# One fused network on one core: a feed-forward's second product moved into the next normalisation, and the waits of an expert stage's last stores moved to one engine

## The diff under test

The second products of a text encoder layer leave the layer's second stage and become the `source` of the next `layernorm` stage, which is the first of the next layer or the closing one. In the two-chunk form of that stage, the products of the second half of the columns are interleaved with the normalisation of the first half. The bias `b2` is copied to a place of its own by ScalarE, since the layer's vectors are now fetched at that stage's start. The last four stores of the expert stage signal a semaphore of their own, which GpSimd waits for at the start of `combine`, not at the end of the expert stage. The numbers of filler products change in five places.

```diff
@@ layernorm, TensorE
-            if source:
+            if source and source.landed:
+                pe.wait_ge(*source.landed)
+            if source and n_ch == 2:
+                source_products(0)
+                source_products(1, (0,))
+                mean(pe, 0)
+                source_products(1, (1,))
+                variance(pe, 0)
+                keep_warm(nc, m, 7, 1)
+                mean(pe, 1)
+                keep_warm(nc, m, 7, 1)
+                spread_out(pe, 0)
+                keep_warm(nc, m, 7, 2)
+                variance(pe, 1)
+                keep_warm(nc, m, 7, 2)
+                spread_out(pe, 1)
+            elif source:
@@ layernorm, SyncE
+                if at_once:
+                    at_once(sp)
@@ layernorm, ScalarE (source form: square, shift(0) before the last deviation)
                     if gamma and c == last:
+                        if vectors:
+                            act.wait_ge(*vectors)
                         shift(0)
                     deviation(c)
@@ layernorm, VectorE
+            if source and n_ch == 2:
+                add_source(0)
+                centre(0)
+                add_source(1)
+                invert(0)
+                centre(1)
+                scale(0)
+                invert(1)
+                scale(1)
@@ text_encoder
+    def second(landed):
+        return Source(full(hid), lambda k, j: w2[:, k, j * P:j * P + P], 8, add_to(nc, m, x, lambda j: b2[:, j:j + 1]),
+                      landed)
         layernorm(nc, m, full(x), full(xn), halves, lambda k: lv("ln1_s", k), lambda k: lv("ln1_b", k), work=work,
-                  vectors=landed("layer_vectors"), ahead=first_ahead,
+                  vectors=landed("layer_vectors"), ahead=first_ahead, source=None if first else second(
+                      (m.landed["down"], layer * 16 * len(FETCHED["down"]))),
+                  at_once=None if first else lambda sp: fetch_layer(sp, m, d, "layer_vectors", layer),
+        def up_drain(j, o, n, acc, link):
+            if j == 0 and o == 0:
+                nc.scalar.copy(b2, m.lvec[:, L["b2"]:L["b2"] + KD])
+            return nc.scalar.activation(hid[:, j, o:o + n], acc, ACT.Gelu, bias=lv("b1", j))
...
-                      landed("up"), hidden=hid, second_w=lambda k, j: w2[:, k, j * P:j * P + P],
-                      second_drain=add_to(nc, m, x, lambda j: lv("b2", j)), second_landed=landed("down"),
+                      up_drain, landed("up"),
...
-              lambda k: m.v("lnf_s", k), lambda k: m.v("lnf_b", k), fold=TEXT, work=work)
+              lambda k: m.v("lnf_s", k), lambda k: m.v("lnf_b", k), fold=TEXT, work=work,
+              source=second((m.landed["down"], LAYERS * 16 * len(FETCHED["down"]))))
@@ route (first mixture)
-                keep_warm(nc, m, 4, 88)
+                keep_warm(nc, m, 4, 82)
@@ the stage that makes the expert table
-            keep_warm(nc, m, 6, 34)
+            keep_warm(nc, m, 6, 40)
@@ expert stage, GpSimd
-            last = all_rounds(pool, step, ROUND)
-            for r in range(ROUND):
-                pool.wait_ge(stored[r], last * 16 + 16)
+            all_rounds(pool, step, ROUND)
@@ expert stage, ScalarE (the last four stores)
-                    store(n, (r - 1) % ROUND)
+                    store(n, (r - 1) % ROUND, m.last_stored if until == ROUND and r else stored[(r - 1) % ROUND])
...
-            store(value(last, 0, ROUND - 1), ROUND - 1)
+            store(value(last, 0, ROUND - 1), ROUND - 1, m.last_stored)
@@ combine, GpSimd
+            pool.wait_ge(m.last_stored, 4 * 16)
             for n in range(4 * NWIDE_T):
@@ combine, TensorE (turn_sum)
+                if t >= 5:
+                    keep_warm(nc, m, 6, 14 if t < 8 else 9)
                 pe.wait_ge(weighed, 4 * (t + 1))
@@ last attention, TensorE
+                if 1 <= b <= 3:
+                    keep_warm(nc, m, LAST_T, 6)
                 pe.wait_ge(q_out_ready, b + 1)
...
-                    keep_warm(nc, m, LAST_T, 7 if b else 40)
+                    keep_warm(nc, m, LAST_T, 7 if b else 24)
```

More of the change, by code:

```diff
@@ L50 @@
 GATHER_SEM = 109
-SEMS = 24
+SEMS = 28
 SEM0 = 110
@@ L178, with __init__ @@
 class Source:
-    def __init__(self, src, w, n_in, drain):
-        self.src, self.w, self.n_in, self.drain = src, w, n_in, drain
+    def __init__(self, src, w, n_in, drain, landed=None):
+        self.src, self.w, self.n_in, self.drain, self.landed = src, w, n_in, drain, landed
 def keep_warm(nc, m, bank, products):
@@ L191, in layernorm @@
 def layernorm(nc, m, src, dst, chunks, gamma=None, beta=None, fold=None, work=None, ahead=None, vectors=None,
-              then=None, behind=None, twice=False, beside=None, source=None, spread_first=False):
+              then=None, behind=None, twice=False, beside=None, source=None, spread_first=False, at_once=None):
     cen, sq = work or (m.s1, m.s2)
@@ L259, in spread_out, with source_products @@
             spread(inv[c], spread_at(c)).then_inc(spread_ready, 1)
-        def source_products(c):
+        def source_products(c, js=range(KD)):
             o, n = chunks[c]
-            for j in range(KD):
+            for j in js:
                 for k in range(source.n_in):
@@ L370, in _ @@
                 behind[1](pe, normed, *behind_sems)
-        if ahead or (then and then.behind):
+        if at_once or ahead or (then and then.behind):
             @block.sync
             def _(sp):
+                if at_once:
+                    at_once(sp)
                 if source:
@@ L552, in setup @@
     m.pairs = nc.dram_tensor("pairs", (N, 8), F32).ap()
+    m.last_stored = nc.alloc_semaphore("last_stored", num=GATHER_SEM + 57)
     m.pairs_landed = nc.alloc_semaphore("pairs_landed", num=GATHER_SEM + 59)
@@ L559, in setup @@
     m.eps = nc.alloc_sbuf_tensor("eps", [P, 2], F32)
+    m.b2 = nc.alloc_sbuf_tensor("b2", [P, KD], F32)
     m.scrap = nc.alloc_sbuf_tensor("scrap", [P, 1], F32)
@@ L765, in text_encoder, with encoder_layer @@
     lv = lambda name, k: m.lvec[:, L[name] + k:L[name] + k + 1]
-    chunks = [(0, nt)]
-    def encoder_layer(layer, first_ahead, last=False):
+    b2 = m.b2[:, :]
+    def second(landed):
+        return Source(full(hid), lambda k, j: w2[:, k, j * P:j * P + P], 8, add_to(nc, m, x, lambda j: b2[:, j:j + 1]),
+                      landed)
+    def encoder_layer(layer, first_ahead, first=False, last=False):
         def landed(name):
@@ L814, in encoder_layer @@
                       lambda k, j: w1[:, k, j * P:j * P + P], 8,
-                      lambda j, o, n, acc, link: nc.scalar.activation(hid[:, j, o:o + n], acc, ACT.Gelu,
-                                                                      bias=lv("b1", j)),
-                      landed("up"), hidden=hid, second_w=lambda k, j: w2[:, k, j * P:j * P + P],
-                      second_drain=add_to(nc, m, x, lambda j: lv("b2", j)), second_landed=landed("down"),
+                      up_drain, landed("up"),
                       behind=None if last else lambda sp: fetch_layer(sp, m, d, "up", layer + 1)))
@@ L822, in ahead @@
         def ahead(sp):
-            fetch_layer(sp, m, d, "layer_vectors", layer)
             fetch_layer(sp, m, d, "down", layer)
         return ahead
-    encoder_layer(0, lambda sp: fetch_scan(sp, m, d))
+    encoder_layer(0, lambda sp: fetch_scan(sp, m, d), first=True)
     with nc.Fori(1, LAYERS - 1) as layer:
         encoder_layer(layer, start_ahead(layer))
-    encoder_layer(LAYERS - 1, start_ahead(LAYERS - 1), True)
+    encoder_layer(LAYERS - 1, start_ahead(LAYERS - 1), last=True)
     h4 = m.h[:, :, :].rearrange("p k (b t) -> p k b t", t=SEQ)
     layernorm(nc, m, full(x), lambda k, o, n: h4[:, k, o // TEXT:(o + n) // TEXT, 1 + PATCHES:SEQ], halves,
-              lambda k: m.v("lnf_s", k), lambda k: m.v("lnf_b", k), fold=TEXT, work=work)
+              lambda k: m.v("lnf_s", k), lambda k: m.v("lnf_b", k), fold=TEXT, work=work,
+              source=second((m.landed["down"], LAYERS * 16 * len(FETCHED["down"]))))
 def pieces(base, n):
@@ L1674, in _, with store @@
         def _(act):
-            def store(n, r):
+            def store(n, r, done):
                 at = n * P if isinstance(n, int) else act.snap(n * P)
@@ L1678, in store @@
                 act.wait_ge(m.y_cleared, 16)
-                act.dma_start(y_rows[bass.ds(at, P), :], y[r]).then_inc(stored[r], 16)
+                act.dma_start(y_rows[bass.ds(at, P), :], y[r]).then_inc(done, 16)
             def step(i, r, until=2 * ROUND):
```

## What the kernel has to compute

```python
x = emb[tokens] + pos_emb[:T][None]
for l in range(L):                                   # L = 4
    x = x + ssm(layernorm(x, ln1_s[l], ln1_b[l]), A_diag[l], B[l], C[l], D[l])
    h = layernorm(x, ln2_s[l], ln2_b[l])
    h = gelu(einsum('btd,df->btf', h, w1[l]) + b1[l])          # 256 -> 1024
    x = x + einsum('btf,fd->btd', h, w2[l]) + b2[l]            # 1024 -> 256
return layernorm(x, lnf_s, lnf_b)
```

```python
order = argsort(flat_e)                       # (token, expert) pairs by expert
gate, up = ragged_dot(xs, wg, sizes), ragged_dot(xs, wu, sizes)
ys = ragged_dot(silu(gate) * up, wd, sizes) * flat_w[order][:, None]
out = zeros.at[tok].add(ys)                   # two groups, top 2 of 32 experts each
```

## The kernel as it stood

| what | value |
|---|---|
| median of 3 runs | 1571.03 us (1569.22 to 1571.53) |
| the profiled execution: its own time, and its span | 1570.81 us, 1569.0 us |
| busy: TensorE (PE) / VectorE (DVE) / ScalarE (ACT) / GpSimd (POOL) | 1357.6 / 818.8 / 598.1 / 531.8 us |
| granted TensorE clock, mean; at 172 to 187 us; at 806 to 870 us | 0.951; 1.00; 0.50 |
| PE busy in 850 to 860 us (10 us) | 10.00 us |
| five filler products (L188) at 157.11 us, granted clock full there | 1.24 us |
| last store of the expert stage issued; next work of PE and DVE | 797.55; 806.03 and 806.07 us |

### Its profile

The page is one execution under the profiler, slowest core; times in us unless marked ns, Lnnn a source line. Parts: engine busy times, 40 slices in busy tenths (PEclk is TensorE's granted clock), DMA queues, the critical chain, the costliest instruction groups (busy, mean ns, idle before and its releaser), DMA issues. The chain is left out here.

```text
span 1569.0 us, 23875 instructions
## 1 busy us (share of the span) xinstructions
PE 1357.6 (87%) x8142; PEld 896.7 (57%) x8220; DVE 818.8 (52%) x1943; ACT 598.1 (38%) x1373; POOL 531.8 (34%) x655
## 2 busy tenths in 40 slices
PE   7999998967888799988846899899999968779998
PEld 4766775523444456777724578666666535446554
DVE  2123124779999857334345559523331469964222
ACT  3353435864656412233321134351341123334233
POOL 1000001259999800555537056100001057740000
PEclk9999999989999998899965899999999989999999
DMA  8111106200000021699932000110000200000000
GB/s 284 37 38 64 54 1 264 99 0 0 1 1 1 1 83 31 184 291 288 290 115 83 27 1 2 55 54 1 1 28 0 107 1 2 2 1 1 1 0 29
DMA packets 54910, 99.01 MB, mean 63 GB/s; under 512 B 11527, under 2 KB 33720, under 8 KB 52384
## 3 DMA queue, kind: packets, MB, share of 16 engines
q1 hardware_dynamic: 38304, 78.21, 14.5%
q0 software_dynamic: 5568, 9.60, 2.4%
q10 hardware_dynamic: 10944, 9.97, 1.8%
HBM read 76.75 MB, written 26.41 MB: 66 GB/s over the span
## 5 line engine op out<-in xcount | busy, mean ns | idle before, releaser
L188 PE MATMUL ps<-pick,ident_bf 128*128 128x512 bf16 x589 | 164.8, 392 | 37.6 <-ACT big L2369 13.0
L188 PEld LDWEIGHTS ps<-pick,ident_bf 128*128 128x128 bf16 x667 | 64.0, 102 | 106.8 <-issue 22.8
L1175 POOL TENSOR_TENSOR s<-s,wa 128x690 f32<-128x690 f32 (+1 forms) x64 | 107.2, 1692 | 16.4 <-DVE s L1211 15.3
L1079 PE MATMUL ps<-s,ident 128*128 128x345 f32 (+1 forms) x256 | 96.8, 490 | 17.6 <-POOL s L1175 17.3
L1650 PE MATMUL ps<-big 128*128 128x128 f32 x608 | 84.7, 282 | 21.6 <-DMA big<-in_experts 11.5
L1650 PEld LDWEIGHTS ps<-big 128*128 128x128 f32 x608 | 73.6, 191 | 32.9 <-issue 21.8
L913 POOL TENSOR_TENSOR xn<-s 128x1104 f32<-128x1104 f32 x2 | 5.0, 2514 | 257.6 <-SPq L94 257.6
L1623 POOL DMA_INDIRECT big<-x_rows,block_idx x76 | 77.8, 1024 | 32.0 <-POOL idle L1622 22.5
L293 PE MATMUL ps<-big,wa 128*128 128x256 f32 (+1 forms) x352 | 86.0, 405 | 0.6 <-ACT s L234 0.6
L1123 ACT ACTIVATE s<-big,small 128x340 f32<-128x340 f32 (+1 forms) x120 | 64.8, 591 | 34.4 <-DVE s L1211 22.7
L293 PEld LDWEIGHTS ps<-big,wa 128*128 128x128 f32 x352 | 66.7, 190 | 18.4 <-issue 0.8
(11 more groups left out here) (358 smaller groups left out, 3129.6 us busy)
## 6 DMA issues: line engine op xcount, KB each, us to landing
big<-in_experts SPq DMA_DIRECT2D x76, 256.0 KB
y_rows<-zeros SPq DMA_DIRECT2D x1, 13824.0 KB, 37.9
big<-in_experts SPq DMA_DIRECT2D x76, 128.0 KB
y_rows<-big ACTq DMA_DIRECT2D x76, 128.0 KB
wa<-in_w SPq DMA_DIRECT2D x8, 1024.0 KB, 4.8
wb<-in_pick SPq DMA_DIRECT2D x1, 2048.0 KB, 12.7
wa<-in_fc_q SPq DMA_DIRECT2D x2, 1024.0 KB, 6.2
wb<-in_mw SPq DMA_DIRECT2D x1, 2048.0 KB, 8.2
```

Of the source, the lines that this page charges most:

```text
L188: nc.tensor.matmul(m.bank(bank), m.ident_bf[:, :], m.pick[:, 0:BANK], start=True, stop=True)
L1079: ins = nc.tensor.matmul(m.bank(Y, width[g]), m.ident[:, :], seen[s % 3][:, e * width[g]:(e + 1) * width[g]], start=False, stop=i == PAIRS ...
L1175: nc.gpsimd.tensor_tensor(both(seen[s % 3], width[g]), both(state[s % 3], width[g]), c_rows[:, 2 * i:2 * i + 2, 0:width[g]], ALU.mult).the ...
```

## On the chip

The kernel now needs 0.53% less time.

The changed kernel took 1561.2 us (median of 4 runs, 1560.31 to 1563.63) against 1570.65 us for the kernel before beside it (median of 4). The ratio is 0.9947, with a 95% interval of 0.9924 to 0.9970: faster by about 9 us, 0.5%. The profiled execution took 1560.31 us, its span is 1558.4 us.

The account below looks back on a forecast made before the run. TensorE was taken to set the pace in the text encoder. The terms summed as 1571 + 4 (encoder) + 4 (combining fillers) - 1 (stores) - 1 (other fillers) = 1577, less 2 for the clock: 1575.0 us, range 1564 to 1583.

Parts of the forecast that it names:

- The other filler counts: Filler products outside the combining stage: they mostly fill waits, -1 us in all, from the last attention.
- 2 us off for fillers that lift the clock sooner: No stage named: 2 us taken off the sum of 1577 us, since the fillers may lift the clock sooner.
- The last stores: Start of the combining stage: the gathers still wait for the same stores and start perhaps 1 us earlier, -1 us.
- The text encoder: Four junctions of the encoder's layers: each about 1 us longer with the second products moved, +4 us.
- The combining stage's late fillers: 14 fillers before each late turn: about 7 us more by the stage's end, -3 us in the next stage's means.
- The last attention's fillers: Last attention: the source of the -1 us given for the other fillers, which mostly fill waits.
- The strongest way to the other side: Combining stage's filled tail costs nothing, its clock saves 4 us, encoder junctions break even: 1565 us; faster by over 0.2%: chance 0.30.

## Review

### Why the prediction was wrong

The forecast was slower, 1575 us; the kernel became faster, by 9.4 us between the medians. The main cause is two delays of the kernel before that the change removed and the forecast did not see: 6.2 us more for the expert table's products at half clock, and 6.3 us of GpSimd's drain behind the expert stage. With the filler number changed alone the kernel took 1563.8 us, and with that drain taken out of the way alone 1562.29 us, each against 1569.88 us.

- **The other filler counts, forecast to fill waits and to be worth nothing outside the last attention: this step failed.** Ahead of the 96 expert-table products, 34 fillers ended 1.38 us early. Some 2 us after the products began the granted clock fell from 1.00 to 0.50 (2.4 to 1.2 GHz), and they took 19.61 us. With 40 fillers there was no gap, the clock stayed, and they took 13.45 us; with that one number changed alone they took 13.44 us, and the kernel 1563.8 us against 1569.88 us. Six fewer fillers in the routing stage gave another 1.3 us, since 88 outlasted VectorE's work. The timeline has the gap and the clock; the forecast had no term for these two stages, although the diff touched them. Its 2 us off for fillers that lift the clock sooner point the right way, but name no stage and rest on no row. The Trainium skill (TensorE: Matmul & The Clock Gate, Part 1: The HAM clock gate) says that a hardware block sets the array's clock by how busy TensorE has been of late; the trace agrees in that the clock fell soon after the gap and, in the kernels without the gap, did not. That it then stayed at 0.50 for 23.9 us, while the profile counts TensorE as busy, does not follow from that sentence, and its cause stays open.
- **The last stores, forecast as 1 us: this step failed as well.** The forecast took the 8 us between the last store and the next stage for the stores' landing, which any wait for them must pay. By the trace the last store had landed at 799.2 us, 1.7 us after its issue at 797.55 us; what followed was GpSimd's drain of 6.27 us (an instruction that each engine runs at the end of a stage, before it signals the others), which could begin only when its waits for the stores were over. The change gained 7.4 us (9.35 to 1.94 us from last store to first gather). A single wait against a constant at the old place left 9.25 us, twice as many waits 9.49 us, and the same wait on ScalarE, still in the expert stage, 2.99 us.
- **The text encoder, forecast as +4 us: right.** The four junctions, from a layer's first products to the end of the next normalisation, cost 4.5 us: 149.48 us in sum, and 144.94 us with the old encoder put back alone. In the kernel before, the second products ran behind the first without a gap and hid the last Gelu; now the meeting stands in front of them, the first half's mean between them, and a whole normalisation of one half behind them. That last part takes 7.9 us, where the forecast had added up about 8.
- **The combining stage's late fillers, forecast as +7 us there and -3 us behind: right in kind.** They cost 5.5 us, so the term was mis-sized by 1.5 us. The stretch behind them was 2.8 us shorter than before; with the fillers alone taken out, 1.9 us of the gain there was lost.
- **The last attention's fillers, forecast as part of -1 us: not resolved.** Its stretch took 136.2 us before and 133.9 us after, but 135.8 and 138.1 us in two other kernels with the new numbers, and 136.2 to 138.1 us in four more with the old.

The strongest way to the other side that the forecast named, an encoder that breaks even and a tail that costs nothing, is not what happened either: both cost about what was forecast. That the 1565 us of this way lie closer to the measured time than the forecast is luck. In sum the parts that are shown make -7.4 - 7.4 + 4.5 + 5.5 - 2.8 = -7.6 us, and -6.7 us with 1.9 for the 2.8. The 9.4 us measured differ from either by less than the interval's half width of about 3.6 us. The rest of the program, from the ternary feed-forward on, was 5.2 us shorter in the one trace after than in the one before; the change touches there only the last attention's fillers. That stretch spans 654.5 to 658.8 us among the five kernels with the old numbers, and 649.8 to 664.2 us among the three with the new ones, so no cause is given for it.

### What to carry to other kernels

When a diff changes the number of filler products, look in the timeline at what each group of fillers meets: here six fillers too few, 1.3 us of them, cost 6.2 us, and six that outlasted the work cost their own 1.3 us. Where an engine has issued indirect DMAs in a stage, look at its drain before you let it wait at the stage's end: here the drain came behind that wait and held everybody up, and it helped to give the wait to ScalarE, and a little more to put it behind the meeting. And when a wait is put down to a transfer, compare the time at which it landed with the time at which the waiting engine next did something; what lies between is not the transfer's.

### What the runs showed of the hardware

- GpSimd's drain at the end of the expert stage, after 76 indirect gathers, took 6274 ns in each of the four kernels in which it began more than 10 us after the last gather, the same to the nanosecond, and ended 6.3 us after the last gather where it began beside it (784.5 + 7.39 against 784.57 + 1.02 us). Over the 31 meetings of the kernel before its median was 41 ns (`L94 POOLq DRAIN  x31: 34/41/18129`). In the combining stage, with 36 gathers, it ran 18.13 us from 846.35 us, beside the last gathers, and ended 3.0 us after the last of them (860.54 + 0.90 us). At the start of the kernel, with four gathers that took 7.0 to 10.4 us to land, it ended 9.7 us after the last gather's issue was over, and 0.2 us after that gather landed. That it takes the longer beyond the last landing the more gathers there were would fit these three, and was not tried. The Trainium skill (VectorE: DVE Perf Modes, The DRAIN you can't avoid) tells of a drain of about 12 ns, the same on all five engines, beside the one behind each VectorE operation; neither is this one, and here the measurement decides.
- Four more waits on GpSimd that were already met cost 0.14 us together, also against a value in a register.
- Behind a gap of 1.38 us, and some 2 us into the products that followed, the clock fell to 0.50 and stayed there for 23.9 us in the kernel before, over all the rest of the table's products, with TensorE busy for 10.00 of the 10 us from 625 to 635; in the changed kernel, without the gap, the same products kept a clock of 1.00.
